# Weight loads of routed expert groups made conditional on a change of expert

## The chip, the cores and the metric

One core of one Trainium2 chip runs the whole program. The metric is the device time of one execution in microseconds; three timed executions of the kernel before are known, and one more execution was recorded by the hardware profiler.

## What is computed

The reference adds two residual stages to `x`, of shape (4, 512, 512). The first is attention between the normalized `x` and a context, 8 heads of 64. The second is a mixture of experts over the 2048 tokens, of 512 features each; with the helper functions left out it is:

```python
xt = x.reshape(b * s, d)
scores = sigmoid(xt @ gate_w.T)                       # 8 experts
top_scores, top_idx = jax.lax.top_k(scores, 2)
top_scores = top_scores / (sum(top_scores) + 1e-20) * 2.5
combine = sum(one_hot(top_idx, 8) * top_scores[..., None], axis=1)
h = einsum('td,edh->eth', xt, w1)                     # w1, w3: (8, 512, 352)
u = einsum('td,edh->eth', xt, w3)
y = einsum('eth,ehd->etd', silu(h) * u, w2)           # w2: (8, 352, 512)
routed = einsum('etd,te->td', y, combine)
shared = silu(xt @ sw1) * (xt @ sw3) @ sw2
x = x + routed + shared
```

All tensors are float32.

## The kernel before

The program has two blocks, one after the other: `attention_block` and `experts_block`. Each block is written out by hand as one instruction stream for each engine, and the streams meet only at semaphores. The change touches the second block, and one helper that both use.

Tokens are handled in groups of 256. `experts_block` first runs 8 groups through the shared expert, then NX = 23 groups through routed experts (the number that the 4096 routed rows can need at most, as each expert's rows are padded to whole groups). Group G of the code's `step(G, ...)` counts both kinds; s is the number of a routed group, 0 to 22. The float32 products are made from three products of split numbers: each operand x is the sum of a high part, rounded to the type fp32r, and the low part that is left, so every product costs three matmuls (L1263 to L1265 for the hidden layer, L1278 to L1280 for the way back).

Which expert a routed group belongs to is found on the chip. VectorE's `places()` (from L1173) counts the rows of each expert, rounds up to whole groups, and makes `group_e` (L1200), one integer for each group; groups are in order of their expert, and those that are not needed count as expert 7. Each small instruction there waits for the one before it through `routed(...)`; the one of L1200 raises `group_made`. The rest of `places()` makes the slot of each routed row, which GpSimd scatters into a table (L954 to L958, 32 indirect transfers) and reads back.

For a routed group s the work goes as follows:

- GpSimd gathers the 256 rows of the group from DRAM into `x_rows` (`fetch`, L976, two indirect transfers). SyncE copies them in blocks (`spread`, L907, by `spread_blocks`, L45, eight transfers), and VectorE transposes them (`turn`, L50).
- SyncE loads the expert's weights (`load_group`, L889): it reads the expert's number into a register and issues one transfer for each of w1 and w3 (L63) and two for w2 (L67, L68), by `load_part`. The float32 copies `w_f` have one buffer for each of the three. A load waits until VectorE has taken the copy of the group before (L884, L886).
- ScalarE rounds the weights to their high halves (`upper_high`, `lower_high`: L75, L78, L79), after it has waited for the load's semaphore against a count that grows with the group. VectorE subtracts to get the low halves (L86 for w1 and w3, L89 and L90 for w2). The halves have two sets of buffers, taken in turn.
- ScalarE rounds the transposed rows (`x_hi`, L1026) and VectorE makes their low part (`x_lo`, L1096).
- TensorE makes the hidden layer (`up`, in three tiles) and the result y (`down`). Its order in a step is: the first tile of the next group, then `down` of this group, then the other two tiles of the next group.
- ScalarE scales y with the routing weight into `y_sb` (`weight_y`, L1040, one buffer for each half of the group). It waits there until the same half of the group before has been added. In its order `x_hi` comes after `weight_y`.
- GpSimd adds the half to the output in DRAM with an indirect accumulating transfer (`add`, L987). Each add waits for the one before it to land, so the two of a group and those of neighbouring groups never overlap.

The order of SyncE's stream is written out by hand in L909 to L931. In its loop each group has, one after the other, w1 and w3 of one group, the block copies of the same group, and w2 of the group before. GpSimd's order is: first add, second add, two gathers four groups ahead, and the copy of the slot numbers two groups ahead.

The names that the change touches are `load_part` (L59), `load` and `load_group` (L879, L889) and `places()` (L1173, its line L1200).

Of the kernel before, what the change touches and what calls it, by code (L numbers as in the profile page):

```python
# [25 lines left out]
ALU = mybir.AluOpType  # L26
# [5 lines left out]
I32 = mybir.dt.int32  # L32
U32 = mybir.dt.uint32

P = 128
# [6 lines left out]
def spread_blocks(sp, blocks, rows, landed):  # L42

    for a in range(4):
        sp.dma_start(blocks[a * 32:(a + 1) * 32], rows[:, bass.ts(a, P)]).then_inc(landed, 16)  # L45
# [10 lines left out]
    return 32 if part == 2 else 16  # L56


def load_part(sp, weights, part, w, landed):  # L59

    f = weights["f"][part]
    if part < 2:
        sp.dma_start(f[:, :, :], w.rearrange("(p c) h -> p c h", p=P)).then_inc(landed, 16)  # L63
        return
    m = f.shape[1] - 1
    H = w.shape[0]
    sp.dma_start(f[:, 0:m, :], w[0:m * P].rearrange("(m p) n -> p m n", p=P)).then_inc(landed, 16)  # L67
    sp.dma_start(f[0:H - m * P, m, :], w[m * P:H]).then_inc(landed, 16)  # L68


def split_high(nc, weights, part, p, made):
# [21 lines left out]
def attention_block(nc, ctx, dims, dram, keep):  # L93
# [130 lines left out]
    def _(sp):  # L224
# [62 lines left out]
        for n, w in enumerate((dram["sw1"], dram["sw3"], dram["sw2"])):  # L287
            load_part(sp, weights, n, w, w_landed[n])
# [466 lines left out]
def experts_block(nc, ctx, dims, dram, keep):  # L755

    T, L, E, H = dims["T"], dims["L"], dims["E"], dims["H"]
# [3 lines left out]
    NX = 2 * T // GROUP + E - 1  # L761
# [5 lines left out]
    def sb(name, shape, dt=F32):  # L767
        return ctx.enter_context(nc.sbuf_tensor(name, shape, dt))
# [4 lines left out]
    def sem(name):  # L773
        return ctx.enter_context(nc.semaphore(name))

    x1, xt, ident, ones_f = keep["x1"], keep["xt"], keep["ident"], keep["ones_f"]
    gate_t, logits_t, x_rows, weights = keep["gate_t"], keep["logits_t"], keep["x_rows"], keep["weights"]
# [47 lines left out]
    past = sb("past", [1, NX + 1, E])  # L825
    group_f = sb("group_f", [1, NX + 1])
    group_e = sb("group_e", [1, NX + 1], I32)
    table = sb("table", [P, 2 * NX, 2], U32)

    ps_h = [ps(f"ps_h{m}", [P, 2, GROUP]) for m in range(MH)]  # L830
# [8 lines left out]
    S = {n: sem(n) for n in names}  # L839
    x_landed = [sem(f"rows_landed{p}") for p in range(2)]  # L840
    blocks_landed = [sem(f"blocks_landed{p}") for p in range(2)]
    w_landed = [S["w1_landed"], S["w3_landed"], S["w2_landed"]]
# [10 lines left out]
    def at_least(v, bound):  # L853

        return not isinstance(v, int) or v >= bound
# [20 lines left out]

    @block.sync
    def _(sp):
        def load(k, w, parts):  # L879

            for part in parts:
                if k is not None and at_least(k, 2):
                    if part < 2:
                        sp.wait_ge(S["upper_lo_made"], 2 * k - 3 + part)  # L884
                    else:
                        sp.wait_ge(S["lower_lo_made"], 2 * k - 2)  # L886
                load_part(sp, weights, part, w[part], w_landed[part])

        def load_group(s, parts):  # L889
            e = sp.value_load(group_e[0:1, bass.ds(s, 1)], min_val=0, max_val=E - 1)  # L890
            load(s + 1, [dram["w1"][e], dram["w3"][e], dram["w2"][e]], parts)

        def store(t):
            sp.wait_ge(S["y_taken"], t + 1)
            sp.dma_start(out[bass.ts(t, P), :], x1[:, t, :]).then_inc(S["out_stored"], 16)

        def spread(s, h, p):

            sp.wait_ge(x_landed[p], 32 * (h + 1))
            if at_least(s, 2):  # L900
                sp.wait_ge(S["turned"], 2 * (s - 1))
            else:
                sp.wait_ge(S["xlo_made"], 2 * NS)
            if not isinstance(s, int):
                sp.sem_inc(S["sp_passed"], 1)
            for j in range(2):
                spread_blocks(sp, x_blocks[p][:, j], x_rows[:, 2 * p + j, :], blocks_landed[p])  # L907

        with sp.Fori(0, NS - 2) as t:  # L909
            store(t)  # L910
        sp.wait_ge(S["group_made"], 1)
        load_group(0, (0, 1, 2))
        for t in range(NS - 2, 2 * NS - 4):
            store(t)
        spread(0, 0, 0)
        spread(1, 0, 1)
        load_group(1, (0, 1))
        for t in range(2 * NS - 4, 2 * NS - 2):
            store(t)
        load_group(2, (0, 1))  # L920
        spread(2, 1, 0)
        for t in range(2 * NS - 2, 2 * NS):
            store(t)
        load_group(1, (2,))
        with sp.Fori(0, (NX - 3) // 2) as k:
            for u in range(2):
                s = k * 2 + (3 + u)
                load_group(s, (0, 1))
                spread(s, k + (1 + u), 1 - u)
                load_group(k * 2 + (2 + u), (2,))  # L930
        load_group(NX - 1, (2,))  # L931
# [160 lines left out]
    def _(dve):  # L1092
# [80 lines left out]
        def places():  # L1173
# [5 lines left out]
            def routed(ins):  # L1179

                steps[0] += 1
                ins.then_inc(S["route_step"], 1)
                dve.wait_ge(S["route_step"], steps[0])
# [13 lines left out]
            routed(nc.vector.tensor_tensor(past[:, :, :], ends[0:1, :].unsqueeze(1).to_broadcast([1, NX + 1, E]),  # L1197
                                           iota_g[:, :].unsqueeze(2).to_broadcast([1, NX + 1, E]), ALU.is_le))
            routed(nc.vector.tensor_reduce(group_f[:, :], past[:, :, :], AX.X, ALU.add))
            nc.vector.tensor_scalar(group_e[:, :], group_f[:, :], float(E - 1), None, ALU.min).then_inc(S["group_made"], 1)  # L1200
            routed(nc.vector.tensor_tensor(starts[:, :], ends[:, :], need[:, :], ALU.subtract))
            routed(nc.vector.scalar_tensor_tensor(starts[:, :], starts[:, :], float(GROUP), before[:, :], ALU.mult,
                                                  ALU.subtract))
# [40 lines left out]
        for m in range(MH):  # L1244
            hidden(0, m)
        run(dve, step, places)

    @block.tensor
# [129 lines left out]
```

## Time and profile before

| | us |
|---|---|
| timed executions, median of 3 | 773.03 |
| lowest and highest of them | 767.81, 773.43 |
| span of the profiled execution | 799.6 |

No time is given for the profiled execution beside its span, the time from its first to its last instruction. It is 26.6 us above the median of the timed ones. All times of single instructions and waits come from the profiled execution; all times on a row count from its span's start.

The profile names engines PE (TensorE's matmuls), PEld (its weight loads), DVE (VectorE), ACT (ScalarE), POOL (GpSimd) and SP (SyncE). L987 is line 987 of the kernel. A row of instructions gives start, duration, engine, line and operation, then output and inputs, the count, and in brackets how long the engine was idle before it and what ended that. Indirect and plain transfers appear in the streams of POOL and SPq with the time of their issue, not of the transfer. The names `xt` and `x_rows` stand for the block copies too, as their buffers lie inside these tensors.

In the profiled execution the attention block ends near 276 us. The shared groups run from there to about 430 us, with a stretch from 322 to 355 us in which TensorE issues few matmuls; the routed groups run from there to the end.

### The profile page before, as it was taken

The page shows a single profiled execution, that of the slowest core. Times are in us where ns is not written, and L with a number is a line of the kernel's source. Part 1 is how long each engine was busy: PE and PEld are TensorE (multiplying, and loading weights), DVE is VectorE, ACT ScalarE, POOL GpSimd, SP SyncE. Part 2 cuts the span into 40 slices and gives each one's busy share as a digit, 9 for nine tenths or more (in the row PEclk, how much of TensorE's full clock was granted, in tenths as well). Part 3 has the DMA queues.
Part 4 walks back from the last instruction along what each step waited for, and adds up shares of the span by engine and source line. Part 5 has one row for each costly group of instructions (what it writes and reads, how often), then busy time and mean ns, then how long its engine had stood idle before and what let it go on. Part 6 is the DMA issues. An engine that isn't in the chain of part 4 may idle for free. (4 is left out here: it accounts for less than half of the span.)

```text
span 799.6 us, 12964 instructions
## 1 busy us (share of the span) xinstructions
PE 668.5 (84%) x3516; PEld 535.8 (67%) x3516; DVE 556.0 (70%) x914; ACT 389.6 (49%) x564; POOL 388.0 (49%) x442
## 2 busy tenths in 40 slices
PE   3799989989999799519999799888987879879891
PEld 2555555555555189319998798778876869769780
DVE  5589999999998757005478586677766758658660
ACT  3667777877877521001135454364454434535330
POOL 4477777777775302762020354344544345434422
PEclk9999999999999899759999999899998889988996
DMA  7264344344344211006167778977788867877753
GB/s 213 92 197 119 109 123 138 103 127 132 102 129 158 79 4 54 2 14 204 52 198 228 207 215 236 284 204 207 225 269 233 206 191 215 275 225 216 212 111 39
DMA packets 90012, 126.88 MB, mean 159 GB/s; under 512 B 11864, under 2 KB 51960, under 8 KB 89984
## 3 DMA queue, kind: packets, MB, share of 16 engines
q1 hardware_dynamic: 78432, 102.29, 39.9%
q0 software_dynamic: 11552, 24.25, 15.3%
q8 instruction: 13, 0.21, 0.1%
q14 instruction: 15, 0.12, 0.1%
HBM read 89.19 MB, written 21.05 MB: 138 GB/s over the span
## 5 line engine op out<-in xcount | busy, mean ns | idle before, releaser
L1263 PE MATMUL ps_h<-x_hi,w_hi 128*128 128x256 f32 x744 | 220.2, 296 | 52.6 <-DVE x_lo L1096 45.9
L1264 PE MATMUL ps_h<-x_lo,w_hi 128*128 128x256 f32 x744 | 218.0, 293 | 9.0 <-issue 9.0
L1265 PE MATMUL ps_h<-x_hi,w_lo 128*128 128x256 f32 x744 | 217.3, 292 | 9.4 <-issue 9.4
L1263 PEld LDWEIGHTS ps_h<-x_hi,w_hi 128*128 128x128 f32 x744 | 142.8, 192 | 57.6 <-issue 50.4
L987 POOL DMA_INDIRECT out_dram<-y_sb,slots_out x46 | 100.2, 2178 | 159.3 <-DMA out_dram<-y_sb,slots_out 106.5
L1265 PEld LDWEIGHTS ps_h<-x_hi,w_lo 128*128 128x128 f32 x744 | 143.2, 192 | 11.9 <-issue 11.9
L1264 PEld LDWEIGHTS ps_h<-x_lo,w_hi 128*128 128x128 f32 x744 | 142.8, 192 | 10.0 <-issue 8.8
L697 PE MATMUL ps_o<-probs,v_t 128*128 128x512 f32 x256 | 120.3, 594 | 0.2 <-DVE v_t L522 0.2
L1040 ACT ACTIVATE y_sb<-ps_y,slots_out 128x512 f32<-128x512 f32 x46 | 31.7, 689 | 151.2 <-DMA out_dram<-y_sb,slots_out 114.6
L1032 ACT ACTIVATE silu<-ps_h 128x256 f32<-128x256 f32 (+1 forms) x93 | 33.0, 373 | 128.8 <-PE ps_h L1265 102.7
L528 DVE TENSOR_REDUCE qmax<-ps_max 128x2 f32<-128x1024 f32 x64 | 78.3, 1224 | 15.2 <-PE ps_max L655 13.1
L86 DVE TENSOR_TENSOR w_lo<-w_f,w_hi 128x1408 fp32r<-128x1408 f32 x48 | 75.9, 1618 | 4.5 <-ACT w_hi L75 3.8
L1278 PE MATMUL ps_y<-w_hi,g_hi 128*128 128x512 f32 x186 | 75.5, 406 | 2.2 <-DVE w_lo L90 0.8
L1096 DVE TENSOR_TENSOR x_lo<-xt,x_hi 128x512 fp32r<-128x512 f32 x62 | 40.2, 689 | 53.4 <-ACT x_hi L1026 52.9
L655 PE MATMUL ps_max<-k_hl,q_hi 128*128 128x512 f32 x128 | 51.3, 484 | 29.4 <-ACT q_lo L394 14.3
L1279 PE MATMUL ps_y<-w_lo,g_hi 128*128 128x512 f32 x186 | 73.5, 395 | 0.0
L697 PEld LDWEIGHTS ps_o<-probs,v_t 128*128 128x128 f32 x256 | 48.7, 190 | 36.7 <-issue 31.4
L403 ACT ACTIVATE probs<-ps_s,s_pair 128x1024 f32<-128x1024 f32 x64 | 67.8, 1110 | 10.4 <-PE ps_s L681 5.6
L1280 PE MATMUL ps_y<-w_hi,g_lo 128*128 128x512 f32 x186 | 72.6, 391 | 0.0
L75 ACT ACTIVATE w_hi<-w_f 128x1408 fp32r<-128x1408 f32 x48 | 64.4, 1374 | 13.4 <-DMA w_f<-in_L_ffn_w_dram 13.4
L50 DVE STREAM_TRANSPOSE xt<-xt 128x512 f32<-128x512 f32 x46 | 49.0, 1119 | 20.3 <-DMA xt<-x_rows 20.3
L976 POOL DMA_INDIRECT x_rows<-xn,slots_in x46 | 47.8, 1040 | 27.3 <-POOL slots_in L966 18.2
(126 smaller groups left out, 1119.1 us busy)
## 6 DMA issues: line engine op xcount, KB each, us to landing
w_f<-in_L_ffn_w_dram SPq DMA_DIRECT2D x46, 704.0 KB
w_f<-in_L_ffn_w_dram SPq DMA_DIRECT2D x23, 512.0 KB
xt<-x_rows SPq DMA_DIRECT2D x184, 64.0 KB
xd<-in_x_dram SPq DMA_DIRECT2D x64, 128.0 KB, 2.6
kd<-in_ctx_dram SPq DMA_DIRECT2D x64, 128.0 KB, 2.6
w_f<-in_L_ffn_w_dram SPq DMA_DIRECT2D x23, 192.0 KB
k_rows<-in_ctx_dram SPq DMA_DIRECT2D x64, 64.0 KB, 2.0
x<-in_x_dram SPq DMA_DIRECT2D x2, 2048.0 KB, 10.7
```

What stands on the lines that cost most here:

```text
L75: nc.scalar.activation(hi[:, :, :], f[:, :, :], ACT.Copy).then_inc(made, 1)
L86: nc.vector.tensor_tensor(lo[:, :, :], f[:, :, :], hi[:, :, :].bitcast(F32), ALU.subtract).then_inc(made, 1)
L403: nc.scalar.activation(probs[p][:, c, :], ps_s[:, c, :], ACT.Exp, scale=s_pair[:, bass.ts(i, 1)]).then_inc(exp_done, 1)
L528: nc.vector.tensor_reduce(qmax[p][:, 2 * half:2 * half + 2], ps_max[:, :, :], AX.X, ALU.max).then_inc(max_taken, 1)
L697: last = nc.tensor.matmul(ps_o[p][:, :], v_t[b][:, c, p:p + 2, :], probs[p][:, c, :], start=c == 0, stop=c == KC - 1)
L987: nc.gpsimd.indirect_dma_start(out, bass.IndirectOffsetOnAxis(ap=slots_out[p][:, j, 0:1], axis=0), y_sb[j][:, :], None, compute_op=ALU.add ...
L1263: nc.tensor.matmul(acc, hi[:, c, cols], x_hi[b][:, c, :], start=c == 0, stop=False)
L1264: nc.tensor.matmul(acc, hi[:, c, cols], x_lo[b][:, c, :], start=False, stop=False)
L1265: last = nc.tensor.matmul(acc, lo[:, c, cols], x_hi[b][:, c, :], start=False, stop=c == KC - 1)
L1278: nc.tensor.matmul(ps_y[j][:, :], g_hi[0:r, m, tokens], hi[0:r, m, :], start=m == 0, stop=False)
L1279: nc.tensor.matmul(ps_y[j][:, :], g_hi[0:r, m, tokens], lo[0:r, m, :], start=False, stop=False)
L1280: last = nc.tensor.matmul(ps_y[j][:, :], g_lo[0:r, m, tokens], hi[0:r, m, :], start=False, stop=m == MH - 1)
```

## The change

The condition of a load is new: a flag `fresh`, one integer for each group, which is 1 for group 0 and for each group whose expert is another than that of the group before, otherwise 0. `load_group` reads it into a register for every group but group 0 and gives it to each of the group's four transfers as their condition. A transfer whose condition is 0 moves nothing and still raises its semaphore. `w_f` then still holds the weights of the same expert. The rounding and subtraction of the weights, the waits and the order of all streams stay.

To make the flag, VectorE's line L1200 becomes four instructions: the expert number as a float (`group_c`), the flag of group 0, the comparison of neighbours, and the copy of the number into the integer `group_e`, which raises `group_made` now.

```diff
-def load_part(sp, weights, part, w, landed):
+def load_part(sp, weights, part, w, landed, wanted=None):
...
-        sp.dma_start(f[:, :, :], w.rearrange("(p c) h -> p c h", p=P)).then_inc(landed, 16)
+        sp.dma_start(f[:, :, :], w.rearrange("(p c) h -> p c h", p=P), cond=wanted).then_inc(landed, 16)
...
-    sp.dma_start(f[:, 0:m, :], w[0:m * P].rearrange("(m p) n -> p m n", p=P)).then_inc(landed, 16)
-    sp.dma_start(f[0:H - m * P, m, :], w[m * P:H]).then_inc(landed, 16)
+    sp.dma_start(f[:, 0:m, :], w[0:m * P].rearrange("(m p) n -> p m n", p=P), cond=wanted).then_inc(landed, 16)
+    sp.dma_start(f[0:H - m * P, m, :], w[m * P:H], cond=wanted).then_inc(landed, 16)
...
+    group_c = sb("group_c", [1, NX + 1])
+    fresh = sb("fresh", [1, NX + 1], I32)
...
-        def load(k, w, parts):
+        def load(k, w, parts, wanted):
...
-                load_part(sp, weights, part, w[part], w_landed[part])
+                load_part(sp, weights, part, w[part], w_landed[part], wanted)
...
-            load(s + 1, [dram["w1"][e], dram["w3"][e], dram["w2"][e]], parts)
+            wanted = None
+            if at_least(s, 1):
+                wanted = sp.value_load(fresh[0:1, bass.ds(s, 1)], min_val=0, max_val=1)
+            load(s + 1, [dram["w1"][e], dram["w3"][e], dram["w2"][e]], parts, wanted)
...
-            nc.vector.tensor_scalar(group_e[:, :], group_f[:, :], float(E - 1), None, ALU.min).then_inc(S["group_made"], 1)
+            routed(nc.vector.tensor_scalar(group_c[:, :], group_f[:, :], float(E - 1), None, ALU.min))
+            routed(nc.vector.memset(fresh[:, 0:1], 1))
+            routed(nc.vector.tensor_tensor(fresh[:, 1:NX + 1], group_c[:, 1:NX + 1], group_c[:, 0:NX], ALU.not_equal))
+            nc.vector.tensor_copy(group_e[:, :], group_c[:, :]).then_inc(S["group_made"], 1)
```

## Rows read from the trace of the kernel before

**Rows 1.** The page's 40 slices: busy tenths of the DMA engines

```profile
DMA  7264344344344211006167778977788867877753
```

**Rows 2.** Busy time by stretch: length, engines (instructions), granted clock, DMA share, GB/s

```profile
360.00:400.00 40.00, 40.00 (x279) 37.76 (x278) 20.41 (x46) 6.64 (x16) 4.60 (x8) 0.96 0.42 128
435.54:773.58 338.04, 292.16 (x1909) 269.12 (x1908) 237.17 (x359) 155.46 (x231) 144.53 (x120) 0.93 0.79 223
```

**Rows 3.** Waits of the whole span: total us, times, longest

```profile
ACT y_sb L1040 <- DMA out_dram<-y_sb,slots_out: 114.6, 21, 10.7
POOL out_dram L987 <- DMA out_dram<-y_sb,slots_out: 106.5, 20, 7.9
...
DVE x_lo L1096 <- ACT x_hi L1026: 52.9, 14, 7.9
...
PE ps_h L1263 <- DVE x_lo L1096: 45.9, 16, 6.6
...
ACT w_hi L75 <- DMA w_f<-in_L_ffn_w_dram: 13.4, 15, 2.8
```

**Rows 4.** GpSimd's timeline, scatter-adds alone

```profile
445.12 3.47 POOL L987 DMA_INDIRECT out_dram<-y_sb,slots_out  x1 [7.88 <-DMA out_dram<-y_sb,slots_out]
...
500.11 1.63 POOL L987 DMA_INDIRECT out_dram<-y_sb,slots_out  x1 [1.09 <-ACT y_sb L1040]
509.17 3.47 POOL L987 DMA_INDIRECT out_dram<-y_sb,slots_out  x1 [7.43 <-DMA out_dram<-y_sb,slots_out]
...
521.74 1.62 POOL L987 DMA_INDIRECT out_dram<-y_sb,slots_out  x1 [0.81 <-ACT y_sb L1040]
...
738.60 3.72 POOL L987 DMA_INDIRECT out_dram<-y_sb,slots_out  x1 [4.03 <-issue]
...
779.29 1.55 POOL L987 DMA_INDIRECT out_dram<-y_sb,slots_out  x1 [4.14 <-issue]
784.61 1.54 POOL L987 DMA_INDIRECT out_dram<-y_sb,slots_out  x1 [3.77 <-DMA out_dram<-y_sb,slots_out]
790.00 1.55 POOL L987 DMA_INDIRECT out_dram<-y_sb,slots_out  x1 [3.84 <-DMA out_dram<-y_sb,slots_out]
```

**Rows 5.** VectorE's timeline, the subtraction of w1 and w3, one period

```profile
508.05 3.15 DVE L86 TENSOR_TENSOR w_lo<-w_f,w_hi 128x1408 fp32r<-128x1408 f32 x2
```

**Rows 6.** VectorE's timeline, x_lo of two shared groups

```profile
372.79 1.29 DVE L1096 TENSOR_TENSOR x_lo<-xt,x_hi 128x512 fp32r<-128x512 f32 x2
...
398.08 1.29 DVE L1096 TENSOR_TENSOR x_lo<-xt,x_hi 128x512 fp32r<-128x512 f32 x2
```

**Rows 7.** Busy time by stretch, four periods from first add to first add

```profile
583.36:595.83 12.47, 10.91 (x63) 10.11 (x64) 9.43 (x14) 6.78 (x10) 6.24 (x6) 0.86 0.79 200
653.20:665.53 12.33, 10.78 (x55) 10.05 (x56) 11.29 (x17) 7.28 (x12) 6.29 (x6) 0.73 0.70 158
...
748.35:760.64 12.29, 10.40 (x67) 9.12 (x68) 8.73 (x13) 7.06 (x11) 3.38 (x4) 1.00 0.80 215
760.64:773.58 12.94, 11.82 (x83) 10.84 (x82) 8.81 (x18) 5.06 (x10) 3.35 (x3) 1.00 0.62 131
```

**Rows 8.** VectorE's timeline in `places()`

```profile
308.85 0.17 DVE L1194 TENSOR_SCALAR need<-need_up 128x8 f32<-128x8 f32 x1
```

**Rows 9.** SyncE's timeline: first weight load, and one period's block copies and w2

```profile
362.10 0.84 SPq L63 DMA_DIRECT2D w_f<-in_L_ffn_w_dram  x2
...
503.31 5.10 SPq L45 DMA_DIRECT2D xt<-x_rows  x8
509.34 0.40 SPq L67 DMA_DIRECT2D w_f<-in_L_ffn_w_dram  x1
```

**Rows 10.** Waits of SyncE's queue: total us, times, longest

```profile
SPq L905 <- DMA x_rows<-xn,slots_in: 81.8, 10, 10.4
SPq L901 <- DMA x_rows<-xn,slots_in: 52.0, 9, 8.5
...
SPq L63 <- DVE w_lo L86: 15.1, 10, 6.0
```

## The prediction

> **What bounds the kernel now.** I read first the page's 40 slices, of 20 us each [rows 1]. From the 21st on (400 us and later, the routed groups) the DMA engines are at 6 to 9 tenths until the last two slices, where most slices before lie at 2 to 4. So I cut the span into stretches [rows 2]. From 360 to 400 us the shared groups run with TensorE busy without a gap. From the first scatter-add of the first routed group (435.54 us) to the first scatter-add of the 22nd (773.58) there are 21 periods, 338.04 us, mean 16.10 us; TensorE is busy in 292.16 of them, at a granted clock of 0.93, with 0.79 of the DMA engines' time taken and 223 GB/s moved. That stretch has to be explained.
>
> Next the waits [rows 3]. Read upward they are one chain: TensorE waited 45.9 us for x_lo, VectorE 52.9 us for x_hi, and ScalarE, which makes x_hi right after it has scaled y, waited 114.6 us for the scatter-adds of the group before to land. GpSimd waited 106.5 us for the same adds. The weights themselves are hardly waited for: 13.4 us over 48 conversions. A loader that looks at what is waited for would leave the weight loads alone; they matter by what they do to the adds.
>
> The adds one by one [rows 4]: the two of a group are issued in turn, the second when the first has landed, the next group's first when the second has. Beside weight loads the pair issued at 500.11 and 509.17 took 9.06 and 12.57 us to the next issue (to 521.74). At the end of the kernel, with nothing else in flight, the steps are 5.32 (779.29 to 784.61) and 5.39.
>
> Not all of this is DMA. The add at 509.17 lies 3.47 us on GpSimd, against 1.55 at the end [rows 4], and it began inside VectorE's subtraction of the upper weights' high halves, 508.05 to 511.20 [rows 5]. The second adds of the groups with even number, ten from group 0 (445.12, 3.47 us) to group 18 (738.60, 3.72 us), all last over 3.3 us and all begin inside such a subtraction; those of the odd groups are shorter. So every other group loses about 2.0 us (3.47 and 3.72 less the 1.55, 1.9 and 2.2) to VectorE, and that regularity belongs to the kernel's order, not to the loads.
>
> The floor below all this is TensorE: in the shared groups the same matmuls repeat every 12.65 us (VectorE's x_lo at 372.79 and, two groups on, at 398.08) [rows 6].
>
> **The change part by part.** *Loads skipped.* The reference's routing on its own inputs, worked out on the host, gives the eight experts 2, 3, 3, 2, 3, 2, 2 and 2 groups, 19 in all; the four groups that pad the 23 count as the last expert. So of the 22 conditional loads seven stay (groups 2, 5, 8, 10, 13, 15 and 17) and 15 go, each 704 + 704 + 512 + 192 = 2112 KB. In the period of group s SyncE issues w2 of group s+2 and w1 and w3 of group s+4. So of the 21 periods four keep w2 alone (0, 3, 8, 15), three keep w1 and w3 alone (1, 4, 9), three keep both (6, 11, 13), and 11 keep nothing.
>
> *A period without loads.* The trace has four that are near it [rows 7]: 12.47, 12.33, 12.29 and 12.94 us, mean 12.5. In none of them does a second add meet a subtraction; two of them come after long periods, so TensorE had work in hand. One in which they meet should cost the 2.0 us of [rows 4, 5] more: 14.5. Now the order. When the adds run late, TensorE waits for x_lo; that moves the next subtraction later, past the second add; so that period is short, TensorE catches up, and in the next the two meet again. Those are the alternating lengths seen now, and no edit touches VectorE's subtractions, which stay for every group. Bounds: 12.65 (no meeting, TensorE's floor) and 14.5 (a meeting each time). I take the mean of 12.5 and 14.5, 13.5, as the alternation is what the rows show.
>
> The Trainium skill, SBUF — State Buffer, section Who interferes with whom, says of a DMA stalled by VectorE that it was one whose descriptors GpSimd writes, starved of a port that the two engines share. By it the 2.0 us has nothing to do with how full the DMA engines are, and the sum stays at 13.5 a period; if the stall came from full DMA engines, it would go with the loads, and the periods would be at the floor. The rows agree with the page so far as the start inside the subtraction goes.
>
> *What the remaining loads cost.* A period with a whole load now takes 16.10 on the mean, 2.6 more than 13.5. By bytes w2 is a third of it (0.87) and w1 with w3 two thirds (1.73). Ends: nothing, as the DMA engines have room once neighbours load nothing, and the full 4 x 0.87 + 3 x 1.73 + 3 x 2.6 = 16.5 us. I take half, 8.2, since a load that stands alone has two periods to land in.
>
> *The sum.* 21 x 13.5 + 8.2 = 291.7 us against 338.04: 46.3 less. The start up to 435.54 us (TensorE in the shared groups) and the tail after 773.58 (serial adds, no load) stay.
>
> *The extra VectorE instructions.* Where one small instruction made the expert numbers, there are four, each waiting for the one before: three more, at a pitch of about 0.21 us (0.17 us for one like L1194, and what lies between two) [rows 8], so 0.6 us. SyncE, which waits for the expert numbers, issues its first weight load at 362.10 us, some 50 us later [rows 8, 9], and that cover hides it. The slot numbers behind them and GpSimd's 32 scatters come 0.6 us later, before the first routed gather has been used; VectorE's next addition of y goes with them. I count the whole 0.6; the other end is nothing.
>
> *SyncE.* Each of the two calls in a period reads one more register. The read that is there now lies with its address work between the last block copy's end (503.31 + 5.10 = 508.41) and the next load's issue at 509.34: at most 0.93 us [rows 9]. So up to 1.9 us a period, or nothing at the other end. Behind it in SyncE's order stand the block copies that VectorE's transposes wait for. SyncE waited 81.8 + 52.0 + 15.1 = 148.9 us [rows 10], 7.1 a period, so its own work is 16.1 - 7.1 = 9.0; with 1.9 it is 10.9, below 13.5: hidden. Without that cover it would be 1.9 x 21 = 40 us. No row shows a skipped transfer. A load's issue takes 0.40 us [rows 9]: skipped ones could save that (four a period, 1.6) or take longer. I take the same 0.40. The waits that guard w_f and the counts that ScalarE waits for stand as they were.
>
> So 799.6 - 46.3 + 0.6 = 753.9 us of span, 45.7 less. The span is that of a profiled execution, and no other time of it is given. The three timed runs have a median of 773.03, 26.6 below it; I take the saving over in full: 727.
>
> **The rivals.** *TensorE's floor everywhere.* With short adds the second one is issued before the subtraction begins, and the alternation dies out: 21 x 12.65 + 8.2 = 273.9, 64.2 less, with the 0.6 back 709. For it: four periods of 12.3 to 12.9 [rows 7]. Against it: they follow or precede long ones, and the ten regular meetings.
>
> *The periods with loads keep their present length.* An add beside weights is slow while any weight is in flight, however much was left out before and after. The ten periods with loads have 160.7 us now; 11 x 13.5 + 160.7 = 309.2, 28.8 less, so 745. For it: the longest adds, as 509.17, stand right at a load's issue (509.34) [rows 4, 9]. Against: with the gathers alone behind them the queues are empty when a load starts.
> By the Trainium skill, DMA: Bandwidth & Descriptors, section Queues, rings and completion order, a DMA engine takes turns between queue rows a packet at a time, which is this rival; the trace agrees that adds and loads slow each other, and no run here shows the turns.
>
> *Slower: SyncE becomes the bound.* If a skipped transfer costs SyncE more than its 0.40 us, by x each, the four of a period make 9.0 + 1.9 + 4x. Above x = 1.3 that is more than 16.1 and the block copies come late for every transpose. At x = 1.8 it is 18.1, 21 x 2.0 = 42 us more: 815. For it: no row shows a skipped transfer. Against: an issue is 0.40 now and SyncE waits 7.1 us a period.
>
> *The transfers aren't skipped.* If the bytes move all the same and only the effect is dropped, nothing is saved: 773.0 + 0.6 = 774. Against it: nothing in the rows; the diff gives the condition to each of the four transfers.
>
> **How the numbers follow.** Forecast 727: 0.46. Floor 709: 0.25. Loads keep their price 745: 0.18. SyncE 815: 0.04. Not skipped 774: 0.03. The 0.04 left lie between 727 and 765. A measurement of this kernel tells about 1% (7.7 us) from no change. Faster by more than that: 0.93, less 0.01 for the upper edge, 0.92; within 1%: 0.04; slower: 0.04. The range: below, the floor with the remaining loads at nothing is 338.0 - 265.7 = 72.4 less, 701, its very end, so 703; above, the loads' rival with 14.0 a period, 154 + 160.7 = 314.7, 23.3 less, 750. Outside lie the last two rivals and the tails of the first two, about 0.17.
>
> **What would show it.** Right: 15 fewer loads, the queue of SyncE with some 32 MB less; the waits of ScalarE and GpSimd for landed adds fall from 114.6 and 106.5 to some 50 to 70; periods without loads of 12.5 and 14.5 in turn; second adds still of 3 to 4 us in every other group; TensorE's wait for x_lo at a third. The floor's rival: second adds all near 1.6 us, x_lo hardly waited for. The loads' rival: long periods exactly at the groups above. SyncE's rival: VectorE waits for the block copies in every group while SyncE waits for no gather. The forecast is wrong at its root if the adds still take 9 us with no load in flight.

## The result and the profile after

The changed kernel takes 730.22 us (median of four, 723.93 to 731.47) against 771.88 for the kernel before (four, 767.81 to 773.43): ratio 0.9477, interval 0.9407 to 0.9547, 41.7 us less. The forecast was 727, in a range of 703 to 750.

The profiled execution of the changed kernel took 729.07 us, its span is 727.3. That span is 72.3 us below the one of before, which isn't the gain: before's profiled execution has a stretch in which TensorE stood, and the median of the timed runs, 771.88, lies 27.7 us below its span. The stretch from 322 to 355 us (columns as in [rows 2]), first of the kernel before, then of the changed one:

```profile
322.00:355.00 33.00, 11.01 (x37) 7.80 (x36) 0.74 (x3) 1.42 (x3) 24.71 (x26) 0.60 0.02 1
```

```profile
322.00:355.00 33.00, 33.00 (x234) 30.90 (x232) 16.50 (x36) 5.65 (x13) 25.08 (x26) 1.00 0.59 115
```

TensorE worked 11 of 33 us before and all 33 after. No run made later shows the gap either. So the change is read from the 21 periods between the first adds alone, the stretch that answers to [rows 2]; in the changed kernel it is

```profile
403.51:701.02 297.51, 279.77 (x1907) 255.72 (x1906) 235.85 (x357) 153.50 (x231) 146.49 (x120) 0.98 0.65 152
```

297.51 us, mean 14.17, against 338.04: 40.5 less, close to the 41.7 timed. That it is so close is in part luck. Apart from the gap's 22.0 us, before's first add also comes 10.0 us later (435.54 - 22.0 against 403.51), so that one execution is some 8 us longer than the timed ones without its gap too. In e2_flag_unused below, which makes all loads and takes the time of the kernel before, the first add comes at 409.22 and the 21 periods take 325.99 us: against that profile the changed kernel saves 28.5 us in them and 5.7 ahead of them. Between the profiles of before and after TensorE's idle time fell from 45.9 to 17.7 us (28.1), and its busy time from 292.16 to 279.77 (12.4) with the same matmuls (1907 and 1909 recorded). The second part is the clock: 292.16 x 0.93 and 279.77 x 0.98 agree within 1%. A TensorE with fewer gaps stayed nearly always at the upper of its two levels (2.4 GHz); before, a larger part went at 1.2.

The page of the changed kernel, its DMA slices and the queue of SyncE:

```profile
span 727.3 us, 13129 instructions
...
DMA  6363443434434622019157585668566858755433
...
q1 hardware_dynamic: 68352, 69.85, 31.5%
```

The queue of SyncE held 102.29 MB before: 32.44 MB less, which is 15 loads of 2112 KB to the last digit. The waits of the whole span, to be put beside [rows 3]:

```profile
POOL out_dram L992 <- DMA out_dram<-y_sb,slots_out: 103.9, 21, 8.6
...
ACT y_sb L1045 <- DMA out_dram<-y_sb,slots_out: 72.4, 19, 6.6
...
DVE x_lo L1101 <- ACT x_hi L1031: 19.7, 11, 3.3
...
PE ps_h L1271 <- DVE x_lo L1101: 18.3, 9, 4.2
...
ACT w_hi L75 <- DMA w_f<-in_L_ffn_w_dram: 9.1, 7, 2.4
```

The chain that ends at TensorE fell from 45.9 to 18.3 us, ScalarE's wait for landed adds from 114.6 to 72.4. GpSimd's hardly moved (106.5 to 103.9): the adds are still issued one after the other, and GpSimd has nothing else to do while one lands.

SyncE's weight transfers in the changed kernel (start, duration of the issue):

```profile
428.47 0.89 SPq L63 DMA_DIRECT2D w_f<-in_L_ffn_w_dram  x2
437.79 0.09 SPq L67 DMA_DIRECT2D w_f<-in_L_ffn_w_dram  x1
...
496.65 0.41 SPq L67 DMA_DIRECT2D w_f<-in_L_ffn_w_dram  x1
```

The w2 at 437.79 is skipped: 0.09 us, against 0.41 for one that is made.

GpSimd at the load of 428.47, and 65 us later where nothing of w1 or w3 has been loaded just before:

```profile
429.06 1.62 POOL L992 DMA_INDIRECT out_dram<-y_sb,slots_out  x1 [0.81 <-issue]
438.83 2.74 POOL L992 DMA_INDIRECT out_dram<-y_sb,slots_out  x1 [8.15 <-DMA out_dram<-y_sb,slots_out]
446.17 1.63 POOL L992 DMA_INDIRECT out_dram<-y_sb,slots_out  x1 [0.80 <-ACT y_sb L1045]
...
494.18 1.59 POOL L992 DMA_INDIRECT out_dram<-y_sb,slots_out  x1 [4.22 <-DMA out_dram<-y_sb,slots_out]
495.21 3.33 POOL L971 COPY slots_in<-table 128x4 uint32 x1
...
502.10 1.90 POOL L992 DMA_INDIRECT out_dram<-y_sb,slots_out  x1 [0.17 <-issue]
```

VectorE's subtractions beside them:

```profile
438.51 1.62 DVE L86 TENSOR_TENSOR w_lo<-w_f,w_hi 128x1408 fp32r<-128x1408 f32 x1 [0.20 <-ACT w_hi L75]
...
495.35 3.15 DVE L86 TENSOR_TENSOR w_lo<-w_f,w_hi 128x1408 fp32r<-128x1408 f32 x2
```

Two things are to be seen. The load is issued 0.59 us ahead of a first add, and that add takes 9.77 us to the next one (429.06 to 438.83), where the one at 488.32 took 5.86 (to 494.18). And late GpSimd work meets a subtraction: the second add at 438.83 lies 2.74 us; where the add comes early, the slot copy behind it is caught in its place (495.21, 3.33 us; alone, at 441.02, it takes 0.76).

The 21 periods, from the starts of the first adds (period s runs from that of group s; in bold those with an add that lies beside a load of w1 and w3 and takes over 7.5 us to the next issue): 12.67, 12.88, **17.11**, 13.39, 13.49, **15.27**, 13.78, **16.64**, 13.60, 12.37, **16.18**, **15.95**, 14.99, 12.21, **16.57**, 12.44, 14.12, 14.32, 13.72, 14.67, 11.14. In periods 2, 5, 7, 10 and 14 it is the first add (7.88 to 10.42 us, the load issued 0.6 to 2.7 us ahead), in period 11 the second (9.36). That one lies beside two loads, w2's, issued at 569.01, and that of w1 and w3 at 572.46; which of them slows it is settled with e7_w13_never below. The six bold ones have 97.72 us, mean 16.29; the other 15 have 199.79, mean 13.32.

### The profile page after: what moved, and what is told of

It reads as the page before. It is cut to its first block and busy times, and to the rows that moved or that the text cites. A ratio compares the mean times of both kernels' runs of the same rounds, so it can differ in the third digit from the quotient of the medians.

```text
span 727.3 us, 13129 instructions
## 1 busy us (share of the span) xinstructions
PE 649.1 (89%) x3516; PEld 518.2 (71%) x3516; DVE 557.2 (77%) x917; ACT 387.7 (53%) x564; POOL 393.8 (54%) x442
## 5 line engine op out<-in xcount | busy, mean ns | idle before, releaser
L1271 PE MATMUL ps_h<-x_hi,w_hi 128*128 128x256 f32 x744 | 212.3, 285 | 18.4 <-DVE x_lo L1101 18.3
L1272 PE MATMUL ps_h<-x_lo,w_hi 128*128 128x256 f32 x744 | 211.1, 284 | 0.0
L1273 PE MATMUL ps_h<-x_hi,w_lo 128*128 128x256 f32 x744 | 210.3, 283 | 0.0
L992 POOL DMA_INDIRECT out_dram<-y_sb,slots_out x46 | 91.2, 1983 | 141.8 <-DMA out_dram<-y_sb,slots_out 103.9
L1271 PEld LDWEIGHTS ps_h<-x_hi,w_hi 128*128 128x128 f32 x744 | 135.5, 182 | 22.5 <-issue 14.9
L1272 PEld LDWEIGHTS ps_h<-x_lo,w_hi 128*128 128x128 f32 x744 | 135.3, 182 | 1.2
L1273 PEld LDWEIGHTS ps_h<-x_hi,w_lo 128*128 128x128 f32 x744 | 136.1, 183 | 0.0
L1045 ACT ACTIVATE y_sb<-ps_y,slots_out 128x512 f32<-128x512 f32 x46 | 31.6, 688 | 113.5 <-DMA out_dram<-y_sb,slots_out 72.4
L528 DVE TENSOR_REDUCE qmax<-ps_max 128x2 f32<-128x1024 f32 x64 | 78.3, 1223 | 15.4 <-PE ps_max L655 13.3
L86 DVE TENSOR_TENSOR w_lo<-w_f,w_hi 128x1408 fp32r<-128x1408 f32 x48 | 76.4, 1622 | 4.8 <-ACT w_hi L75 4.1
L981 POOL DMA_INDIRECT x_rows<-xn,slots_in x46 | 49.9, 1085 | 27.3 <-POOL slots_in L971 19.0
L655 PEld LDWEIGHTS ps_max<-k_hl,q_hi 128*128 128x128 f32 x128 | 21.9, 198 | 56.8 <-issue 34.7
L50 DVE STREAM_TRANSPOSE xt<-xt 128x512 f32<-128x512 f32 x46 | 48.9, 1116 | 16.6 <-DMA xt<-x_rows 16.5
```

Source lines behind the costliest of these rows:

```text
L86: nc.vector.tensor_tensor(lo[:, :, :], f[:, :, :], hi[:, :, :].bitcast(F32), ALU.subtract).then_inc(made, 1)
L528: nc.vector.tensor_reduce(qmax[p][:, 2 * half:2 * half + 2], ps_max[:, :, :], AX.X, ALU.max).then_inc(max_taken, 1)
L655: last = nc.tensor.matmul(ps_max[:, j, :], q_hi[p][:, bass.ts(2 * half + j, P)], k_hl[p][:, :], start=True, stop=True)
L992: nc.gpsimd.indirect_dma_start(out, bass.IndirectOffsetOnAxis(ap=slots_out[p][:, j, 0:1], axis=0), y_sb[j][:, :], None, compute_op=ALU.add ...
L1271: nc.tensor.matmul(acc, hi[:, c, cols], x_hi[b][:, c, :], start=c == 0, stop=False)
L1272: nc.tensor.matmul(acc, hi[:, c, cols], x_lo[b][:, c, :], start=False, stop=False)
```

## The experiments

Each edit is made to the changed kernel, and each ratio is to the kernel before on the same chip. My theory after the result: an add is slow beside a load of w1 and w3, late adds and slot copies meet VectorE's subtractions, and the two costs feed each other (either makes the other larger). Rivals: the loads alone, the meetings alone, or SyncE's added work.

**The changed kernel again (e12_changed_again).** No edit.

> The changed kernel as it is, once more, to stand beside the next three on the same chip. All theories: the ratio to the kernel before as the first time, 0.948 within 0.007. Theory of the lag: the groups whose first add takes over 7.5 us to the next issue are again the six that follow an issue of w1 and w3.

726.03 us, ratio 0.9444 [0.939, 0.9497]. The 21 periods, and the place where a load (SyncE, 500.76) came beside a second add:

```profile
405.19:696.51 291.32, 275.40 (x1895) 253.03 (x1893) 235.37 (x355) 153.93 (x229) 141.59 (x121) 0.99 0.67 155
```

```profile
495.45 4.21 POOL L992 DMA_INDIRECT out_dram<-y_sb,slots_out  x1 [4.15 <-DMA out_dram<-y_sb,slots_out]
505.32 1.63 POOL L992 DMA_INDIRECT out_dram<-y_sb,slots_out  x1 [0.81 <-ACT y_sb L1045]
```

Five of the six loads slow a first add (periods 2, 5, 10, 12 and 14, 7.39 to 9.89 us), the sixth comes beside this second one of period 6 (9.87 us from 495.45 to 505.32), which has w2's load, issued at 498.00, beside it too. Six first adds of over 7.5 us were expected: four are, and the fifth takes 7.39. Which add a load comes beside differs from one execution to the next.

**No conditional load at all (e1_no_loads).**

```diff
-            routed(nc.vector.tensor_tensor(fresh[:, 1:NX + 1], group_c[:, 1:NX + 1], group_c[:, 0:NX], ALU.not_equal))
+            routed(nc.vector.tensor_tensor(fresh[:, 1:NX + 1], group_c[:, 1:NX + 1], group_c[:, 0:NX], ALU.is_lt))
```

> The changed kernel with the flag always 0 after group 0, so that no routed weights are loaded after the first group: groups of the other experts use the first expert's weights. Theory (GpSimd loses about 2 us of nearly every period to VectorE's subtractions, loads or not): the seven loads that are left cost the adds issued right behind them some 15 us together; 715 us, first-add periods of 12.4 to 14.5 us with no add over 7 us until the next issue unless its own issue is stretched over 2 us. Rival 1 (without loads TensorE's floor of 12.65 us a period): about 698. Rival 2 (the seven loads stand alone and cost nothing): 730.

702.15 us, ratio 0.9114 [0.9037, 0.919]: below the 715 of my theory and near the 698 of the first rival. The 21 periods, then waits, then groups (busy us, mean ns):

```profile
402.95:673.04 270.09, 267.19 (x1893) 249.97 (x1892) 234.79 (x355) 154.33 (x229) 143.58 (x121) 1.00 0.59 117
```

```profile
POOL out_dram L992 <- DMA out_dram<-y_sb,slots_out: 91.2, 22, 4.7
...
ACT y_sb L1045 <- DMA out_dram<-y_sb,slots_out: 33.0, 14, 5.2
```

```profile
L992 POOL DMA_INDIRECT out_dram<-y_sb,slots_out x46 | 79.2, 1722 | 118.9 <-DMA out_dram<-y_sb,slots_out 91.2 <-ACT y_sb L1045 14.4 <-issue 13.3
...
L971 POOL COPY slots_in<-table 128x4 uint32 (+1 forms) x23 | 33.9, 1475 | 15.1 <-DMA xt<-x_rows 10.0 <-DMA table<-slots 5.1
```

The mean period is 12.86, all first adds take 5.35 to 6.41 us to the next issue, and TensorE stands for 2.9 us in all. The meetings are still there: the slot copy's mean is 1475 ns, more than the changed kernel's 1242. But with short adds they fall on the copy, which has time to spare; only two adds, both late in the stretch, last over 3 us. So the loads that remain cost 297.51 - 270.09 = 27.4 us, or by the medians 28.1, and those of before 338.04 - 270.09 = 68.0 (55.9 against e2_flag_unused). Skipping 15 of 22 (68%) took 40.5 of these (60%); by the ratios it is 0.0523 of 0.0886 (59%).

**The flag made and read, but not used (e2_flag_unused).**

```diff
-        sp.dma_start(f[:, :, :], w.rearrange("(p c) h -> p c h", p=P), cond=wanted).then_inc(landed, 16)
+        sp.dma_start(f[:, :, :], w.rearrange("(p c) h -> p c h", p=P)).then_inc(landed, 16)
...
-    sp.dma_start(f[:, 0:m, :], w[0:m * P].rearrange("(m p) n -> p m n", p=P), cond=wanted).then_inc(landed, 16)
-    sp.dma_start(f[0:H - m * P, m, :], w[m * P:H], cond=wanted).then_inc(landed, 16)
+    sp.dma_start(f[:, 0:m, :], w[0:m * P].rearrange("(m p) n -> p m n", p=P)).then_inc(landed, 16)
+    sp.dma_start(f[0:H - m * P, m, :], w[m * P:H]).then_inc(landed, 16)
```

> The changed kernel without the condition: the flag is made and read, every load is issued. Theory: the added instructions are hidden, 772 us within 1%. Rival (SyncE's second register read of up to 0.9 us twice a period is on the path): up to 40 us more than before, 812. Rival (the gain was not from the skipped transfers): 730.

767.37 us, ratio 0.9978 [0.9927, 1.0028]: VectorE's three more instructions and SyncE's second register read cost nothing that can be measured. With the skipped transfers' 0.09 us in the changed kernel, the rival of SyncE as the bound falls. Its profiled execution has a span of 761.6 us with all loads made: the gap of TensorE isn't part of the kernel before. Its 21 periods:

```profile
409.22:735.21 325.99, 290.12 (x1906) 263.32 (x1905) 236.68 (x357) 155.25 (x231) 137.77 (x121) 0.95 0.82 231
```

**Which weights (e6_w2_never, e7_w13_never).** One part is never loaded after the first group, through a flag that is always 0.

```diff
+            routed(nc.vector.memset(never[:, :], 0))
...
-                wanted = sp.value_load(fresh[0:1, bass.ds(s, 1)], min_val=0, max_val=1)
+                flag = never if 2 in parts else fresh
+                wanted = sp.value_load(flag[0:1, bass.ds(s, 1)], min_val=0, max_val=1)
```

(in e7_w13_never `0 in parts`)

> The changed kernel, but w2 is never loaded after the first group (all groups use the first expert's w2); w1 and w3 are loaded as in the changed kernel. With no loads at all the time was 702, so the seven loads cost 28 us. Theory (what costs is w1 and w3, issued just before a group's first add, which then takes 8 to 10 us to the next): about 724. Rival (each byte costs the same wherever it falls, w2 is a third): 721 for w2's share taken off, against 711 in the run without w1 and w3. The two kernels together tell: theory 724 and 706, rival 721 and 711.

> The changed kernel, but w1 and w3 are never loaded after the first group; w2 is loaded as in the changed kernel. Theory (w1 and w3 beside the first add are the cost): 706, no first add over 6.6 us to the next issue. Rival (by bytes): 711.

Without w2 721.15 us, ratio 0.9445 [0.9375, 0.9515]: as the changed kernel. Without w1 and w3 707.88, ratio 0.9258 [0.9188, 0.9329], and no first add takes over 6.6 us, as expected. So w1 and w3 are the larger part of what the remaining loads cost, and w2 adds nothing measurable while they are there. From 0.9258 to 0.9114 with no load there are 0.0144 (11 us) that w2 costs when it is alone; the two intervals just touch.

The traces show how w2 can cost. The second add of period 11 and the slot copy that waits for its landing, in the changed kernel, in e7_w13_never (its profiled execution took 717.37 us, its others 703.93 to 709.79) and in e6_w2_never:

```profile
567.48 2.54 POOL L992 DMA_INDIRECT out_dram<-y_sb,slots_out  x1 [4.45 <-DMA out_dram<-y_sb,slots_out]
...
575.58 0.19 POOL L971 COPY slots_out<-table 128x4 uint32 x1 [2.19 <-DMA out_dram<-y_sb,slots_out]
```

```profile
558.72 2.57 POOL L994 DMA_INDIRECT out_dram<-y_sb,slots_out  x1 [4.41 <-DMA out_dram<-y_sb,slots_out]
...
567.11 0.19 POOL L973 COPY slots_out<-table 128x4 uint32 x1 [2.43 <-DMA out_dram<-y_sb,slots_out]
```

```profile
567.92 2.68 POOL L994 DMA_INDIRECT out_dram<-y_sb,slots_out  x1 [4.30 <-DMA out_dram<-y_sb,slots_out]
...
574.10 0.19 POOL L973 COPY slots_out<-table 128x4 uint32 x1
```

The issue is held alike, 2.54 to 2.68 us. With w2 alone beside it (issued at 560.35) the copy follows 8.39 us after the add's start, with both loads 8.10, with w1 and w3 alone (issued at 572.56) 6.18, and then without a wait. So in period 11 it is w2 that slows the add, and in this profile w1 and w3 slow first adds alone. In e7_w13_never w2 is issued while a held second add is still being issued in periods 6, 8 and 11, and these adds take 9.30, 9.68 and 9.63 us to the next first add, where the two held over 3 us in e1_no_loads take 8.34 and 7.83. In e3_one_sbuf_input, the run that follows, no add is held and the seven second adds with a load of w2 take 6.08 to 6.96.

**The subtraction with one input from PSUM (e3_one_sbuf_input).** VectorE's instruction on w1 and w3 keeps its size, but its second input is a column of PSUM.

```diff
-            split_low(nc, weights, part, p, S["upper_lo_made"])
+            f, lo = weights["f"][part], weights["lo"][p][part]
+            other = ps_r[:, 1, 0:1].unsqueeze(2).to_broadcast([P, KC, H])
+            nc.vector.tensor_tensor(lo[:, :, :], f[:, :, :], other, ALU.min).then_inc(S["upper_lo_made"], 1)
```

> The changed kernel with the subtraction of w1 and w3 replaced by an operation of the same size whose second input comes from PSUM (minimum of the weights and a count), so the low halves of w1 and w3 are other numbers. Theory (the stall is GpSimd waiting for VectorE while that reads two inputs from SBUF): the stretched add issues of 2.4 to 4.9 us and slot copies of 2.7 to 3.3 us go back to about 1.6 and 0.8, some 1.5 us a period less; 700 to 712 us. Rival (the stretch comes from full DMA engines or from any long VectorE instruction): 730, stretches as before.

710.52 us, ratio 0.923 [0.9148, 0.9313]. The groups of the changed kernel, then those of this run and its 21 periods:

```profile
L992 POOL DMA_INDIRECT out_dram<-y_sb,slots_out x46 | 91.2, 1983 | 141.8 <-DMA out_dram<-y_sb,slots_out 103.9 <-issue 20.0 <-ACT y_sb L1045 18.0
...
L86 DVE TENSOR_TENSOR w_lo<-w_f,w_hi 128x1408 fp32r<-128x1408 f32 x48 | 76.4, 1622 | 4.8 <-ACT w_hi L75 4.1
...
L971 POOL COPY slots_in<-table 128x4 uint32 (+1 forms) x23 | 28.6, 1242 | 15.2 <-DMA xt<-x_rows 10.1 <-DMA table<-slots 5.2
```

```profile
L1135 DVE TENSOR_TENSOR w_lo<-w_f,ps_r 128x1408 fp32r<-128x1408 f32 x46 | 72.6, 1615 | 2.7 <-ACT w_hi L75 1.9
...
L992 POOL DMA_INDIRECT out_dram<-y_sb,slots_out x46 | 76.1, 1654 | 157.9 <-DMA out_dram<-y_sb,slots_out 121.2 <-ACT y_sb L1045 31.4 <-issue 5.2
...
L971 POOL COPY slots_in<-table 128x4 uint32 (+1 forms) x23 | 15.2, 663 | 15.6 <-DMA xt<-x_rows 10.6 <-DMA table<-slots 5.0
```

```profile
403.31:682.95 279.64, 271.83 (x1892) 250.40 (x1891) 234.65 (x355) 154.03 (x229) 116.39 (x120) 0.99 0.70 162
```

VectorE's instruction is as long as before (1615 ns, 1622 in the changed kernel), and yet the adds fall from 1983 to 1654 ns and the copies from 1242 to 663; no add lasts over 2.13 us. So it is not VectorE's time that holds GpSimd but its second input from SBUF (that the new input is also a single column, and the operation a minimum, no run separates). The Trainium skill, SBUF — State Buffer, section Who interferes with whom, says that a VectorE instruction with two inputs in SBUF contends with GpSimd's reads and one with at most one such input doesn't, outside VectorE's two-port modes; this run agrees (1654 ns against 1983). What is left is the loads by themselves: the periods with w1 and w3 (2, 5, 7, 10, 12, 14) take 14.51 to 16.55 us, their first adds 8.39 to 10.23, and all others 11.70 to 12.88.

**Neither loads nor meetings (e8_neither).** The edits of e1_no_loads and e3_one_sbuf_input together.

> No routed loads after the first group and the subtraction of w1 and w3 with one input from PSUM: both the loads and the hold on GpSimd's port are away, weights and low halves are other numbers. Theory (the two feed on each other: a load makes the adds late, and late adds meet the subtractions; without loads there is little left for the port to cost): 21 first-add periods of 12.65 us, TensorE's floor, and the time within 6 us of the run without loads, ratio 0.905 to 0.912. Rival (the two costs are separate, 28 and 19 us, and add up): ratio 0.887.

697.83 us, ratio 0.9073 [0.9014, 0.9132].

```profile
403.68:669.24 265.56, 265.56 (x1892) 250.02 (x1891) 235.42 (x355) 153.78 (x229) 114.77 (x121) 1.00 0.60 119
```

TensorE never stands: 265.56 / 21 = 12.65, the period of the shared groups [rows 6]. From here the costs can be read, in us of 769: meetings alone 0.9114 - 0.9073, 3.2; loads alone 0.923 - 0.9073, 12.1; both 0.9444 - 0.9073, 28.5. The parts sum to 15.3. Had they simply added, this run would have come out at 0.9114 + 0.923 - 0.9477 = 0.887, below its interval. So some 13 us arise only where both are there. The size is rough: the four ratios leave about 10 us to either side, and the 21 periods give 31.95 - 4.53 - 14.08 = 13.3 with the first profile of the changed kernel, 7.2 with the second.

How the two make each other larger is shown in part. Of the 17.9 us between the first profile of the changed kernel and e3_one_sbuf_input (297.51 - 279.64), 3.8 lie in the six periods with a slow add (97.72 - 93.92) and 14.1 in the other 15: most of the cost isn't at the slow add itself but in later periods. One path is seen, a held second add that falls beside w2's load (period 11 above); that late adds meet more subtractions afterwards is an argument. A rival stays open: either cost alone may be covered in part by the time that GpSimd has to spare in a period, and both together not.

**Adds and subtractions kept apart.** Four kernels try to take the meetings away without changing what is computed: a group's gathers, with the copy of slot numbers before them, between the two adds (e4_fetch_between), each subtraction in four pieces (e5_chopped), the transposes between the two subtractions (e9_turn_between), and the first two together (e10_chopped_between).

```diff
-            add(s, p)
+            add(s, p, [0])
             if at_most(s, NX - 5):
                 fetch(s + 4, h + 2, p)
+            add(s, p, [1])
```

> The changed kernel with GpSimd's copy of the slot numbers and two gathers moved between the two adds of a group. Theory (what follows the second add on GpSimd, 5 to 6 us of copies and gathers, stands on the way to the next add): the step from the second add to the next first falls from about 7.3 to about 6.2 us, the step before it grows by less than 0.5; 710 to 718 us. Rival (the gathers then slow the first add as much as they slowed the second): 730.

```diff
-            split_low(nc, weights, part, p, S["upper_lo_made"])
+            f, hi, lo = weights["f"][part], weights["hi"][p][part], weights["lo"][p][part]
+            for c in range(KC):
+                last = nc.vector.tensor_tensor(lo[:, c, :], f[:, c, :], hi[:, c, :].bitcast(F32), ALU.subtract)
+            last.then_inc(S["upper_lo_made"], 1)
```

> The changed kernel with each subtraction of w1 and of w3 (128x1408) cut into four of 128x352. Theory (GpSimd is held off for as long as VectorE's single instruction lasts, and gets its turn between instructions): stretched add issues of 2.4 to 4.9 us and slot copies of 2.7 to 3.3 us fall to at most 2.2 and 1.4; VectorE's own time grows by under 0.5 us a period; 712 to 720 us. Rival (GpSimd gets no turn while VectorE has the next such instruction ready): stretches as before or up to 0.3 longer, 730 or a little more.

```diff
-                upper_low(s + 3, 1 - b, 1)
-            if routed_2:
                 turn(s + 2, h + 1, b)
+                upper_low(s + 3, 1 - b, 1)
```

> The changed kernel with VectorE's two transposes (2.1 us, one SBUF input) put between the subtraction of w1 and that of w3. Theory (GpSimd gets the port in the gap): add issues and slot copies are held for one subtraction (1.6 us) at most, stretched issues at most 3.2 us and fewer; 716 to 726. Rival (the later w3 subtraction is then late for TensorE, or the total held time is the same): 730 or more.

> Subtractions cut into four as before, and the gathers moved between the two adds as before, together. Theory (with the gathers between, the second add meets the subtractions in every other group, 3.8 us; cutting them takes that back): 12 us less than the changed kernel, ratio 0.932. Rival (the remaining loads set the pace, the rest is covered): as the changed kernel, 0.948.

726.32 us, 0.9438 [0.9363, 0.9512]; 722.23, 0.9474 [0.943, 0.9519]; 724.61, 0.9469 [0.9385, 0.9552]; 726.94, 0.9452 [0.939, 0.9514]. None differs from the changed kernel, and where I expected a gain I was wrong. The groups of e4_fetch_between, then of e5_chopped:

```profile
L992 POOL DMA_INDIRECT out_dram<-y_sb,slots_out x46 | 93.1, 2024 | 62.8 <-ACT y_sb L1046 27.2 <-DMA out_dram<-y_sb,slots_out 21.3 <-issue 14.3
```

```profile
L1135 DVE TENSOR_TENSOR w_lo<-w_f,w_hi 128x352 fp32r<-128x352 f32 x184 | 82.5, 519 | 2.2 <-ACT w_hi L75 2.0
...
L992 POOL DMA_INDIRECT out_dram<-y_sb,slots_out x46 | 81.2, 1766 | 141.5 <-DMA out_dram<-y_sb,slots_out 107.9 <-issue 17.1 <-ACT y_sb L1045 16.4
```

With the gathers moved, the adds are held as long as ever (2024 ns against 1983) and the copies little less (1073 ns against 1242). Cut in pieces, the subtraction lets the adds through sooner (1766) but takes VectorE 82.5 us in place of 76.4. That the one gives back what the other saves is an argument; no run separates them.

**w3 after the block copies (e11_w3_later).** On top of e5_chopped, so that two loads don't stand together beside one add.

```diff
-                load_group(s, (0, 1))
+                load_group(s, (0,))
                 spread(s, k + (1 + u), 1 - u)
+                load_group(s, (1,))
```

> Subtractions cut into four, and w3's load issued after the block copies instead of right behind w1's. Theory (704 + 704 KB beside one first add cost it 3 to 4 us; halved and apart, each add keeps within the slack of about 0.5 us better): first adds after a load at 7 to 8 us instead of 8 to 10, 4 to 8 us less than the changed kernel, ratio 0.938 to 0.943. Rival (the sum of the delays is what counts): as the changed kernel, 0.948; or more, if w3 then lands late for ScalarE, which would wait for it over 2 us in the groups that load.

732.88 us, ratio 0.9547 [0.9496, 0.9598]; the changed kernel on the same chip has 0.9444 [0.939, 0.9497]. It is slower, by some 8 us, and one wait stands out:

```profile
ACT w_hi L75 <- DMA w_f<-in_L_ffn_w_dram: 58.7, 17, 11.7
```

ScalarE waits 58.7 us for weights, where the changed kernel waits 9.1: w3 now comes late, as the rival said. But w3 also lies beside second adds now, of which those of periods 2, 7 and 14 take 9.26, 14.05 and 9.91 us to the next issue; no run tells the two apart. The first adds beside w1 alone still take 6.41 to 10.44 us, where 7 to 8 were expected.

## Why the prediction was right, and where its steps were not

**The sum held, two of its terms not.** 46.3 us less were forecast for the 21 periods, 40.5 came in the two profiles.
- *A period without loads, 13.5.* In the changed kernel the 15 periods with no add beside w1 and w3 have 13.32. But the reason given, that the alternation "belongs to the kernel's order, not to the loads", failed: with no load at all (e1_no_loads) the mean is 12.86 and the meetings, though still there, fall on the copy and cost some 3 us (0.9114 - 0.9073). The 13.32 holds after-effects of the loads in other periods.
- *The remaining loads, 8.2.* This term was mis-sized. In the six bold periods they cost 6 x (16.29 - 13.32) = 17.8 us, about the upper end of 16.5 that I had halved; with their after-effects 27.4. "A load that stands alone has two periods to land in" was the step that failed: the load is issued next to one add, and it is that add which is slow, with however little else in the queues (five times a first add beside w1 and w3, once a second add beside w2).

Against e1_no_loads the first term was 21 x (13.5 - 12.86) = 13.4 us too high and the second 27.4 - 8.2 = 19.2 too low; so the forecast came out 5.8 us low, partly by errors that cancel.

**Which loads cost.** By bytes I gave w2 a third. The runs give w1 and w3 most of it: without w2 the time is the same (e6_w2_never), and the four periods with only w2 (0, 3, 8 and 15, as forecast) have 13.03 on the mean, no more than the rest. What w2 costs alone, 11 us (e7_w13_never), does not show while w1 and w3 are there. And the map of periods was off: the w1 and w3 that I put into periods 1, 4, 6, 9, 11 and 13 are issued at the very end of these, and five of the six act on the first add of the next one. The periods didn't alternate between 12.5 and 14.5 either, and second adds of about 3 us and more came in four groups (12, 17, 18 and 19: 4.27, 2.99, 3.59, 4.86), not in every other one.

**The waits.** TensorE's wait for x_lo at a third: 45.9 to 18.3, 40%. ScalarE's 72.4 lies just above the forecast 50 to 70. GpSimd's should have fallen alike and stayed at 103.9; even with no load it is 91.2. Most of that wait is the landing time that an add has by itself.

**The parts at nothing.** VectorE's instructions in the changed kernel:

```profile
309.99 0.17 DVE L1205 TENSOR_SCALAR group_c<-group_f 1x24 f32<-1x24 f32 x1
...
310.51 0.17 DVE L1208 CAST group_e<-group_c 1x24 int32<-1x24 f32 x1
```

The expert numbers come 0.52 us later, against 0.6 forecast, and e2_flag_unused shows no cost of it or of SyncE's reads. A skipped w2 transfer takes 0.09 us, less than the 0.40 that I took.

**The rivals.** TensorE's floor everywhere needs both costs gone, and then it is there to the hundredth (12.65, e8_neither). That the loads keep their price was right as to the mechanism, an add slow beside a load however much was left out before and after; its 745 was too high, because four of its ten periods had w2 alone, and these came out at 13.03. That loads are slowed by adds too, as the prediction says there, was not looked at. SyncE as the bound fell to e2_flag_unused and the 0.09 us, transfers not skipped to the 32.44 MB.

The saving was taken from the profile's own span and put on the median in full. As to TensorE's gap that was right: its 22.0 us (33.00 - 11.01) with a clock of 0.60 lie at 322 to 355 us, outside the stretch that the sum was made for. But the stretch itself, 338.04, was probably some us longer than a usual one (325.99 in e2_flag_unused, whose profiled execution lies 4.0 us below its median), and the start, which was to stay, came 5.7 us earlier than there. The two errors go opposite ways. How much of the earlier start is the change is open: in the other kernels the first add comes at 402.3 to 410.6.

## What to carry to other kernels

Price the transfers that a change leaves in at the full cost that their neighbours show, and look at which latency-bound instruction is issued right beside each: here 68% of the loads went, and 60% of their cost. Where the trace shows two disturbances on one chain, the cost of either depends on the other being there; take away each alone and then both before giving either a price. And compare the profiled execution's span with the timed runs before reading a difference of spans as a gain.

## What the runs showed of the hardware

- An indirect add of 128 rows takes 5.35 to 6.41 us from issue to the next issue when no weights are in flight (first adds of e1_no_loads) and 7.4 to 10.4 beside a load of w1 and w3, 1408 KB on SyncE's queue (both profiles of the changed kernel). A load of w2 (704 KB) slowed a held second add, 8.39 us from its start to the copy that waits for its landing (e7_w13_never) against 6.18 with w2 skipped (e6_w2_never); beside adds that are not held it shows no cost (6.08 to 6.96 to the next issue, e3_one_sbuf_input).
- GpSimd's plain copy of 128x4 numbers is held by VectorE's two-SBUF-input instruction as the issue of an indirect transfer is: 3.33 us at 495.21, and 663 ns on the mean when the second input lies in PSUM. The longest hold of an add is 4.86 us, and two subtractions of 1.6 us follow each other there:

```profile
681.29 4.86 POOL L992 DMA_INDIRECT out_dram<-y_sb,slots_out  x1 [4.44 <-issue]
```

- A transfer whose condition is 0 takes its queue 0.07 to 0.10 us, against 0.34 to 0.41.
- The kernel before had a gap of 22 us of TensorE in one profiled execution (11.01 busy of 33.00) and in none of the later profiles, all of them of the changed kernel or its edits. Its cause is open.
